# A graph transformer's edge chunks: targets placed modulo 64, products and sums on halves of TensorE

### What is the reference?

```python
N, D, H, L, FF = (6250, 128, 8, 2, 512)      # 200000 edges, dst sorted
src = concatenate([edge_index[0], loops]); dst = concatenate([edge_index[1], loops])
for l in range(L):
    xn = _layernorm(x, ln1_g[l], ln1_b[l])
    deg = segment_sum(ones_like(src), src, n)
    deg = (deg - deg.mean()) / (std(deg, ddof=1) + 1e-06)
    xp = xn + xn @ Wpos[l] + bpos[l] + deg[:, None] * Wdeg[l][0] + bdeg[l]
    q = (xp @ Wq[l] + bq[l]).reshape(n, H, HD)          # k, v alike
    att = einsum('ehd,ehd->eh', q[dst], k[src]) / scale
    att = nan_to_num(clip(att, -50.0, 50.0), nan=0.0, posinf=50.0, neginf=-50.0)
    ex = exp(att - segment_max(att, dst, n)[dst])
    alpha = ex / (segment_sum(ex, dst, n)[dst] + 1e-16)
    aggr = segment_sum((v[src] * alpha[:, :, None]).reshape(-1, D), dst, n)
    x = x + (aggr @ Wo[l] + bo[l])
    h = gelu(_layernorm(x, ln2_g[l], ln2_b[l]) @ W1[l] + b1[l])
    x = x + (h @ W2[l] + b2[l])
# out = layernorm(x_in + x)
```

### What was edited?

A chunk's target is now placed by its number modulo 64, instead of its distance from the window's first row. The first 512 edges of a chunk stand in rows 0 to 63 of the one-hot of targets, the other 512 in rows 64 to 127, so that one product of 512 columns and one ScalarE activation make each of the two one-hots. The query rows are loaded in pieces of 16 rows, each twice (once for each half). A query product uses 64 rows of TensorE, and a sum 64 of its columns, alternately of the lower and the upper half. A chunk's sums go to two accumulators of the ring with a mask for each, and a node tile folds the two halves. The digits of the edges, the masks and the query rows of each chunk are planned in the head.

```diff
+GROUP = 16
+PIECES = HALF // GROUP
+HALF_CH = CH // 2
...
-    fills = {-1: [("turn", u, h) for u in range(2) for h in range(2)]}
+    fills = {-1: [("turn", u, h) for u in range(2) for h in range(parts_of(u))]}
     for u in range(NU):
         ahead = [("source", u + 3, h) for h in range(2) if is_block(u + 3)]
-        turn = [[("turn", u + 2, h)] if u + 2 < NU else [] for h in range(2)]
+        turn = [("turn", u + 2, h) for h in range(parts_of(u + 2))] if u + 2 < NU else []
+        hot = [("hot", u, h) for h in range(parts_of(u))]
         rows = [[("rows", u + 2, i)] if is_block(u + 2) else [] for i in range(4)]
-        fills[2 * u] = turn[0] + rows[0] + turn[1] + rows[1] + ahead
-        fills[2 * u + 1] = [("hot", u, 0)] + rows[2] + [("hot", u, 1)] + rows[3]
+        fills[2 * u] = turn[:1] + rows[0] + turn[1:] + rows[1] + ahead
+        fills[2 * u + 1] = hot[:1] + rows[2] + hot[1:] + rows[3]
     return fills
...
-        plan_table = nc.dram_tensor("plan_table", [3, EP], BF16).ap()
+        plan_table = nc.dram_tensor("plan_table", [NC, 6, HALF_CH], BF16).ap()
...
+        adds = [*itertools.accumulate(2 if chunk else 1 for chunk in of_chunk)]
+        q_loads = [sum(2 * PIECES if of_chunk[m] else 1 for m in range(n % 2, n + 1, 2)) for n in range(L * NU)]
...
+        def hot_columns(n, h):
+
+            if not is_block(n % NU):
+                return 0, HALF_CH
+            ts = part_tiles(n % NU, h)
+            return ts[0] * P, len(ts) * P
...
-                e.wait_ge(apart_made, fill(chunk_unit(m - ROWS), "hot", 1) + 1)
-            e.dma_start(plan[0:3, m % ROWS, :], plan_table[:, c * CH:(c + 1) * CH]).then_inc(plan_in[m % ROWS], 16)
+                e.wait_ge(apart_made, fill(chunk_unit(m - ROWS), "hot", 0) + 1)
+            e.dma_start(plan[0:6, m % ROWS, :], plan_table[c]).then_inc(plan_in[m % ROWS], 16)
...
             if what == "chunk":
-                w = e.value_load(window[0:1, i:i + 1], min_val=0, max_val=NW - 1)
-                e.dma_start(q_win[:, n % 2, :], q_table[l][bass.ds(w * HALF, P), :]).then_inc(q_in[n % 2], 16)
+                for g in range(PIECES):
+                    first = e.value_load(query_rows[0:1, i, g:g + 1], min_val=0, max_val=QROWS - GROUP)
+                    for at in (g * GROUP, HALF + g * GROUP):
+                        e.dma_start(q_win[at:at + GROUP, n % 2, :], q_table[l][bass.ds(first, GROUP), :]
+                                    ).then_inc(q_in[n % 2], 16)
...
         def place_by_edge(e, n, h):
 
+
             edges, of = plan_of(e, n)
-            ts = part_tiles(n % NU, h)
+            at, width = hot_columns(n, h)
             to = fill_bank(e, fill(n, "turn", h))
-            e.matmul(to[:, 0:len(ts) * P], of, edges[:, ts[0] * P:(ts[-1] + 1) * P], start=True, stop=True).then_inc(apart_made, 1)
+            e.matmul(to[:, 0:width], of, edges[:, at:at + width], start=True, stop=True).then_inc(apart_made, 1)
 
         def edge_by_place(e, n, h):
+
             edges, of = plan_of(e, n)
-            ts = part_tiles(n % NU, h)
+            at, width = hot_columns(n, h)
             to = fill_bank(e, fill(n, "hot", h))
-            for t in ts:
-                m = e.matmul(to[:, (t - ts[0]) * P:(t - ts[0] + 1) * P], edges[:, t * P:(t + 1) * P], of, start=True, stop=True)
+            for t in range(0, width, P):
+                m = e.matmul(to[:, t:t + P], edges[:, at + t:at + t + P], of, start=True, stop=True)
             m.then_inc(apart_made, 1)
...
+        def spread_chunk(e, l, u):
+
+            n = unit(l, u)
+            e.wait_ge(apart_read, fill(n, "turn", 0) + 1)
+            e.wait_ge(q_in[n % 2], 16 * q_loads[n])
+            if n >= 1:
+                e.wait_ge(prod_ready, 2 * n)
+            for t in range(T // 2):
+                for h in range(2):
+                    m = e.matmul(q_edge[h][:, t * P:(t + 1) * P], hotT[n % 2][h * HALF:(h + 1) * HALF, t * P:(t + 1) * P],
+                                 q_win[h * HALF:(h + 1) * HALF, n % 2, :], start=True, stop=True)
+                    if t == T // 2 - 1:
+                        m.then_inc(spread, 1)
+
+        def sum_chunk(e, l, u):
+
+            n = unit(l, u)
+            e.wait_ge(apart_read, fill(n, "hot", 0) + 1)
+            e.wait_ge(den_ready, n + 1)
+            e.wait_ge(msg_ready, n + 1)
+            if n >= 1:
+                e.wait_ge(acc_added, adds[n - 1])
+            by_edge = hot[n % 2].rearrange("p t j -> p (t j)")
+            for t in range(T // 2):
+                for h in range(2):
+                    m = e.matmul(edge_sum[h * HALF:(h + 1) * HALF], by_edge[:, t * P + h * HALF:t * P + (h + 1) * HALF],
+                                 msg[n % 2][:, h * T // 2 + t, :], start=t == 0, stop=t == T // 2 - 1)
+            m.then_inc(edge_summed, 1)
+
         def spread_queries(e, l, u, h):
             n = unit(l, u)
             f = 2 * n + h
+            if not is_block(u):
+                if h == 0:
+                    spread_chunk(e, l, u)
+                return
             e.wait_ge(apart_read, fill(n, "turn", h) + 1)
-            e.wait_ge(q_in[n % 2], 16 * (n // 2 + 1))
+            e.wait_ge(q_in[n % 2], 16 * q_loads[n])
             if f >= 2:
                 e.wait_ge(prod_ready, f - 1)
             ts = part_tiles(u, h)
...
+            if not is_block(u):
+                if h == 0:
+                    sum_chunk(e, l, u)
+                return
...
+                lower, upper = ps[0:HALF, 0:MW], ps[HALF:P, 0:MW]
                 if held and j >= JB:
-                    parts = [(ident, acc_b[:, (j - JB) % HELD_B, :])]
+                    mm = e.matmul(ps[:, 0:MW], ident[:], acc_b[:, (j - JB) % HELD_B, :], start=False, stop=True)
+                elif held:
+
+                    e.matmul(lower, fold[:], acc[:, 2 * j % RING_W, :], start=False, stop=True)
+                    mm = e.matmul(upper, fold[:], acc[:, (2 * j + 1) % RING_W, :], start=False, stop=True)
...
-            width = len(part_tiles(n % NU, h)) * P
+            at, width = (512 * h, len(part_tiles(n % NU, h)) * P) if what == "source" else hot_columns(n, h)
             e.wait_ge(apart_made, k + 1)
-            e.activation(to[:, 512 * h:512 * h + width], apart[k % 2][:, 0:width], ACT.Relu, bias=1.0, scale=-1.0
+            e.activation(to[:, at:at + width], apart[k % 2][:, 0:width], ACT.Relu, bias=1.0, scale=-1.0
...
-                    e.wait_ge(spread, 2 * (n - 2) + h + 1)
+                    e.wait_ge(spread, 2 * (n - 1))
...
+        def plan_offsets(e, step):
+
+            e.wait_ge(plan_summed, 3)
+            step(e.tensor_scalar, in_block[:, 0, :], offsets, part_64[:], None, ALU.is_le)
+            step(e.tensor_scalar, in_block[:, 1, :], offsets, part_64[:], None, ALU.is_gt)
...
+            e.tensor_scalar(edge_r.bitcast(I32), seg_dst, HALF - 1, None, ALU.bitwise_and).then_inc(edges_placed, 1)
...
+            step(e.tensor_scalar, is_upper, part[:], HALF - 0.5, None, ALU.is_gt)
+            step(e.tensor_scalar, is_lower, is_upper, -1.0, 1.0, ALU.mult, ALU.add)
+            step(e.scalar_tensor_tensor, out=part_64[:], in0=is_upper, scalar=-float(HALF), in1=part[:], op0=ALU.mult, op1=ALU.add)
...
+                if i == 0:
+                    for h, where in enumerate((is_lower, is_upper)):
+                        step(e.tensor_scalar, place_cols[:, 0, h:2 * DIST:2], coefs, where, None, ALU.mult)
...
             if what == "chunk":
-                done = cleared_by[JB] * l + cleared_by[min(max((i // 2 + AHEAD - RING_W + 1) // 2 + 1, 0), JB)]
+                done = cleared_by[JB] * l + cleared_by[min(max((i // 2 + AHEAD + 1 - RING_W) // 2 + 1, 0), JB)]
                 if done:
                     e.wait_ge(acc_cleared, done)
-                w = e.value_load(window_ring[0:1, i:i + 1], min_val=0, max_val=RING_W - 1)
-                row = acc[:, bass.ds(w, 1), :].rearrange("p a m -> p (a m)")
-                e.tensor_tensor(row, row, edge_sum, ALU.add).then_inc(acc_added, 1)
+                for k in range(2):
+                    w = e.value_load(block_ring[0:1, k, i:i + 1], min_val=0, max_val=RING_W - 1)
+                    row = acc[:, bass.ds(w, 1), :].rearrange("p a m -> p (a m)")
+                    e.scalar_tensor_tensor(out=row, in0=edge_sum, scalar=in_block[:, k, i:i + 1], in1=row, op0=ALU.mult,
+                                           op1=ALU.add).then_inc(acc_added, 1)
                 return
...
+        def plan_queries(e):
+
+            wide = [1, CA, PIECES]
+            rows = query_rows[:].bitcast(F32)
+            e.wait_ge(chunk_based, 1)
+            e.tensor_tensor(rows, group_numbers[:].unsqueeze(1).to_broadcast(wide),
+                            offset[:, 0:CA].unsqueeze(2).to_broadcast(wide), ALU.subtract).then_inc(pool_step, 1)
+            e.wait_ge(pool_step, 13)
+            e.tensor_scalar(query_rows[:], rows, 0.0, float(HALF), ALU.is_lt, ALU.mult).then_inc(pool_step, 1)
+            e.wait_ge(pool_step, 14)
```

(109 more changed lines are left out.)

38 lines of the change are left out of this document (21 added, 17 removed).

### What does the profiler show before the change?

One profiled execution on the slowest core, in us unless ns is written; L12 is line 12 of the kernel. 1 busy time (PEld: TensorE's weight loads), 2 busy tenths in 40 slices (PEclk: granted clock), 3 DMA queues, 4 the chain that ended last, 5 costly groups with the idle time before them and its releaser, 6 DMA issues.

```text
span 4006.5 us, 78336 instructions
## 1 busy us (share of the span) xinstructions
PE 3288.5 (82%) x24748; PEld 2914.0 (73%) x24748; DVE 2723.0 (68%) x6533; ACT 1979.7 (49%) x4673; POOL 2706.5 (68%) x2791
## 2 busy tenths in 40 slices
PE   5947789888898888888887578888888888888886
PEld 4736678777787777777776567777777777777775
DVE  9875666667677776677675356676666677666665
ACT  1412445445455455455554235555555555555554
POOL 4037767767667677677772677777777777777772
PEclk6977889989899999899997789999999999999997
DMA  3043445445445454455452444555455455545542
GB/s 79 13 132 112 122 121 154 134 133 155 125 132 155 117 154 140 119 150 155 147 150 62 119 130 140 153 152 149 144 153 152 143 151 152 150 145 153 149 144 60
DMA packets 359059, 531.06 MB, mean 133 GB/s; under 512 B 69871, under 2 KB 266628, under 8 KB 358456
## 3 DMA queue, kind: packets, MB, share of 16 engines
q0 software_dynamic: 132864, 362.98, 31.5%
q1 hardware_dynamic: 218996, 156.58, 12.9%
q10 hardware_dynamic: 6792, 6.40, 0.5%
HBM read 501.53 MB, written 24.19 MB: 131 GB/s over the span
## 4 chain that ended last, share of the span: by engine, by line
POOL 49%; issue 18%; PE 18%; DVE 9%; ACT 2%; DMA 1%; DVEq 1%; ACTq 0%; SPq 0%; POOLq 0%
POOL kv_ring L1724 49%; PE psum L868 4%; PE psum L854 2%; PE psum L705 2%; DVE att L1463 2%; PE psum L815 1%; PE psum L889 1%; PE psum L730 1%; DVE work L1194 1%; PE psum L831 1%; PE psum L942 1%; PE psum L936 1%; DVEq L1496 1%; DVE scratch L1452 1%; PE psum L824 1%
## 5 line engine op out<-in xcount | busy, mean ns | idle before, releaser
L1724 POOL DMA_INDIRECT kv_ring<-kv_table,src_idx x2768 | 2659.2, 961 | 1039.8 <-issue 832.5
L1044 ACT ACTIVATE scratch<-psum 128x512 f32<-128x512 f32 (+1 forms) x1720 | 981.7, 583 | 954.5 <-PE psum L824 597.3
L854 PEld LDWEIGHTS psum<-q_win,scratch 128*128 128x128 f32 x6712 | 925.9, 202 | 189.6 <-issue 125.2
L854 PE MATMUL psum<-q_win,scratch 128*128 128x128 f32 x6712 | 948.6, 287 | 123.7 <-DVE scratch L1452 116.2
L868 PE MATMUL psum<-scratch 128*128 128x136 f32 x6712 | 1038.9, 301 | 8.8 <-DVE arena L1498 8.7
L1452 DVE TENSOR_TENSOR scratch<-psum,kv_ring 128x512 f32<-128x512 f32 x692 | 448.0, 686 | 718.9 <-DMA kv_ring<-kv_table,src_idx 643.0
L868 PEld LDWEIGHTS psum<-scratch 128*128 128x128 f32 x6712 | 917.1, 204 | 17.5 <-issue 10.0
L1463 DVE TENSOR_REDUCE att<-scratch 128x64 f32<-128x1024 f32 (+1 forms) x430 | 509.7, 1185 | 0.7 <-issue 0.3
L1481 DVE TENSOR_TENSOR scratch<-kv_ring,psum 128x1024 f32<-128x1024 f32 x346 | 418.7, 1210 | 0.3 <-ACT psum L1081 0.3
L831 PE MATMUL psum<-places,plan_mem 128*128 128x128 bf16 x2768 | 284.1, 229 | 151.4 <-ACT arena L1044 88.2
L824 PE MATMUL psum<-plan_mem,places 128*128 128x512 bf16 x692 | 273.9, 397 | 117.7 <-ACT scratch L1044 61.0
(11 more groups left out here) (237 smaller groups left out, 3883.3 us busy)
## 6 DMA issues: line engine op xcount, KB each, us to landing
arena<-kv_table SPq DMA_DIRECT2D x84, 896.0 KB
kv_ring<-kv_table,src_idx POOLq DMA_INDIRECT x2768
q_win<-q_table SPq DMA_DIRECT2D x430, 64.0 KB
work<-kv_table SPq DMA_DIRECT2D x98, 128.0 KB
work<-q_table SPq DMA_DIRECT2D x98, 64.0 KB
kv_table<-work SPq DMA_DIRECT2D x49, 128.0 KB, 2.1
plan_mem<-plan_table SPq DMA_DIRECT2D x346, 6.0 KB
q_table<-work SPq DMA_DIRECT2D x49, 64.0 KB
```

What stands on the lines that cost most here:

```text
L854: m = e.matmul(q_edge[f % 2][:, (t - ts[0]) * P:(t - ts[0] + 1) * P], hotT[n % 2][:, t * P:(t + 1) * P], q_win[:, n % 2, :], start=True, s ...
L1044: e.activation(to[:, 512 * h:512 * h + width], apart[k % 2][:, 0:width], ACT.Relu, bias=1.0, scale=-1.0).then_inc(apart_read, 1)
L1724: e.indirect_dma_start(kv_ring[:, m % RING_KV, t, :], None, kv_table[l], bass.IndirectOffsetOnAxis(ap=src_idx[:, c * T + t:c * T + t + 1], ...
```

### What were the times without the change?

| what | value |
|---|---|
| median of 3 runs | 4001.64 us (3998.04 to 4020.64) |
| profiled execution | 4008.24 us, span 4006.5 us |
| TensorE matmul busy | 3288.5 us (82%) |
| TensorE weight loads busy | 2914.0 us (73%) |
| VectorE busy | 2723.0 us (68%) |
| GpSimd busy | 2706.5 us (68%) |
| ScalarE busy | 1979.7 us (49%) |
| granted TensorE clock | 0.915 of full speed |

### Did it help?

New time over old: 1.0145, so slower.

The changed kernel takes 4064.33 us (median of 8 runs, 4055.47 to 4070.15) against 4003.79 us for the kernel before (8 runs): a ratio of 1.0145, with an interval from 1.0127 to 1.0163. It is slower by about 1.5%, where 2.2% faster was forecast. The profiled execution took 4054.13 us, with a span of 4052.4 us.

A forecast was written before the change was run, and what follows sets the result against it. GpSimd's gathers were taken to set the pace in the edge part. 4002 - 100 of slot waits + 5 of planning gave 3907 us, put at 3915 us with some waits kept; range 3870 to 3985 us.

The forecast's parts named there:

- seven more query loads: On the queue of SyncE: listed among the added work, with no time of their own in the sum.
- the 100 us gained: Edge part: nine tenths of GpSimd's 111 us of waiting for free slots of gathered rows expected to go.
- 5 us of planning: Before the first gather: a few small planning steps, put at 5 us by judgement.
- its other outcome: Edge part: pairs run serially with VectorE's added work in the chain, or queries come late; 4050 us, slower 0.11.
- the gathers' 111 us of waiting for a free slot: GpSimd's 34 waits, 111.2 us, released by VectorE's late message product; nine tenths expected to go.
- the second accumulation: VectorE, each chunk: 293 ns more, about 101 us in all, mostly into time in which VectorE waits.
- set the pace: Edge part: GpSimd's 2,768 gathers and their gaps, 3492 us of the span, bound the kernel, untouched by the change.
- The pairs on halves: TensorE's query products and sums, 4.6 us a unit: side by side, up to about 2.3 us a chunk go.
- The way to the other side: Edge part: serial pairs with VectorE's accumulation and register load in the chain, or late queries; 4050 us, slower 0.11.
- Its 46 us: Loss in the slower outcome of 4050 us: the 111 us stay and half of the accumulation's 101 us are added.

### Why was the prediction wrong?

The forecast was 3915 us; the kernel took 4064 us, against 4004 us before. The main cause is the load of a chunk's query rows: eight DMAs of 16 rows and four register loads in place of one DMA of 128 rows hold SyncE's queue for 5.4 to 6.3 us a chunk in the stretch read, so that the rows come late to TensorE, and through VectorE's late messages the gathers start late. With two DMAs and one register load in their place (the rows of the next 64 targets left out), and everything else of the change, the kernel took 3992.7 us, 72 us less.

- **The step that failed: the loads were counted as free.** The forecast named seven more query loads on SyncE's queue and put them at nothing in its sum, which has only the 100 us gained and 5 us of planning; late queries stood in its other outcome alone, without a price of their own. The trace before already had the price of one load, 0.34 us of SyncE's queue in the median, and showed that queue waiting for TensorE's hot products ahead of a unit's loads. Eight of them with the register loads make 5.39 us from the first issue to the end of the last in the case followed, out of 8.6 us that a unit has (gathers from 278.5 to 3990.2 us, 430 units). TensorE's idle time ahead of the query products rose from 124 to 642 us, and the gathers' wait for a free slot in the second layer, which has no sort, from 2.1 to 46.7 us; with the two loads it was 1.8 us.
- **It is the queue's time and not the number of DMAs.** With two DMAs and nine register loads ahead of them, SyncE about as long in use, the changed kernel took 4070.3 us. In the kernel before, the eight loads alone raised the time from 4003.9 to 4279.6 us. The Trainium skill's page "DMA: Bandwidth & Descriptors", section "Issuing engines are not separate DMA queues", says that the time a sequencer takes to initiate a DMA is usually small relative to the DMA itself. For one load this trace agrees: an issue took 0.35 us in the median, and in the case followed 2.0 us lay between the end of the last issue and the products that waited for it. Eight issues with their register loads took 5.39 us, and that sum decided.
- **Lateness more than fullness.** With a third buffer of query rows and the same eight loads a unit earlier the changed kernel took 4011.4 us: 53 of the 72 us came back, and the loads of the blocks' plans, later in the same queue, then made TensorE wait 181 us.
- **The gain was over-sized.** Nine tenths of the gathers' 111 us of waiting for a free slot were expected to go, because TensorE and VectorE lag and the change gives a chunk's products less to do. With the loads' cost away only 15 us went (96.1 us left). The waits are not spread over the chunks: 109 us of them lie in layer 0, which sorts, and 2 us in layer 1, which doesn't. Where, on top of the two loads, each sort's 40 placing products, 9.5 us in one piece, were cut to two, the wait fell to 53.8 us and the time by 32 us to 3960.5 us. The change leaves these bursts as they were. The forecast read a total and not where its 34 waits stood. Why the other 53.8 us stay is open; the second accumulation and the lower clock may have part in it.
- **The second accumulation was not hidden, while the queries were late.** Without it the changed kernel took 4008.3 us, 56 us less. Removing either the eight loads or this accumulation gives most of the loss back. Whether the two costs add up was not tried, nor what the accumulation costs with the queries in time.
- **What was right.** The gathers' own time did not change: busy time and gaps are 3477 us after and 3492 us before. But they no longer set the pace alone: of the chain that ended last they were 49% before and are 26% in the changed kernel, and TensorE rose from 18% to 29%. The pairs on halves run side by side: a chunk's sixteen query products take 1.16 us at a granted clock of 1.00, and took two pieces of 1.05 us before. The Trainium skill's page "TensorEngine Tiling (Array Packing)", section "Key Properties", says that different tiles can run weight loads and products in parallel; the trace agrees. The way to the other side that the forecast named, with late queries as one part of it, gave 4050 us, and late queries are what happened. Its 46 us were worked out from the accumulation, though, and not from the loads, so that it came so near is in part luck.
- **The lower clock is not the cause of the loss.** The mean granted clock fell from 0.915 to 0.808, but with two DMAs for the queries it was 0.811 in a kernel that was faster than the one before. Whether the lower clock takes part of the gain was not tried.
- **The head.** The first gather starts 9.6 us later, where 5 us had been judged.

### What carries over to other kernels?

Before one transfer is cut into several, add up what the pieces take on the queue that issues them, register loads too, and hold the sum against the time between the wait that releases the queue and the need for the data. Read idle time of the engine that sets the pace by where its waits stand, not by their total: where a total lies in a few bursts, ask first what makes the bursts. When savings are made off the path, see first what the saved engines wait for next.

### What did the runs show of the hardware?

A register load on SyncE takes as much of the queue as a DMA's issue or more. In the changed kernel, with min/median/max in ns, the load is 267 ns, and 147 and 18 ns of address arithmetic and bounds go with it, 432 ns by the medians, where a DMA's issue is 350 ns:

```profile
L648 SPq TENSOR_LOAD <-query_rows x1384: 262/267/711, 299.1 to 3987.4; - x198
L650 SPq DMA_DIRECT2D q_win<-q_table x2768: 315/350/1574, 300.5 to 3988.5; - x198
```

Nine register loads and two DMAs for a chunk cost the kernel about as much as four register loads and eight DMAs (4070 and 4064 us).

At a granted clock of 1.00 a chunk's query products took 1.16 us in place of 2.10 and its sums 1.15 in place of 2.30. But TensorE's busy time fell only from 3288.5 to 2912.9 us, and the mean granted clock fell from 0.915 to 0.808. Products that the change leaves alone got longer: the 1,176 products that fetch the blocks' source rows took 329.7 us before and 367.9 us after. From 3000 to 3500 us TensorE was busy 429 us at a granted clock of 0.96 before, and 367 us at 0.83 after, a mean of the two levels of 2.4 and 1.2 GHz. A chunk's query products, which took 1.16 us at a clock of 1.00, took 2.08 us at 0.50, after a wait of 2.62 us.
